# Prefix products of a gated scan: two 64x64 TensorE tiles per token in place of four 32x32 tiles

### What does this kernel compute?

```python
def _L1_attn_b_ref(x, norm_w, W_v, W_a, W_out):
    D, M = 128, 16
    H = D // M
    h = _rmsnorm(x, norm_w)
    v = (h @ W_v.T).reshape(B, T, H, M)
    gate_logits = (h @ W_a.T).reshape(B, T, H, M, M + 1)
    gates = jax.nn.softmax(gate_logits, axis=-1)
    a0 = gates[..., 0]
    A = gates[..., 1:]
    ...
    def step(state, inp):
        At, ut = inp
        new = jnp.einsum('bhij,bhj->bhi', At, state) + ut
        return (new, new)
    ...
    return x + h_out @ W_out.T
```

### What does the change do?

The padded copy has 64 columns per token, written in four passes, one for each head of four; the transposed gates are block diagonal over 64 columns, and a product uses two 64x64 tiles of TensorE where it used four of 32x32. The padded copy has one slot in place of two. The transposed gates have three slots of their own and a fourth in weights that are no longer used, in place of five; the softmaxed gates have three slots in place of four. The order of the steps is another one on all engines but GpSimd.

```diff
-        RAISED_SLOTS, PADDED_SLOTS, TURNED_SLOTS, PRODUCT_BANKS = 4, 2, 5, 3
+        RAISED_SLOTS, PADDED_SLOTS, TURNED_SLOTS, PRODUCT_BANKS, HALF_ROWS = 3, 1, 4, 3, 64
...
+        def g_turned(g, b):
+            if g % TURNED_SLOTS == TURNED_SLOTS - 1:
+                return spent_weights[b].rearrange("p (t c) -> p t c", c=HALF_ROWS)
+            return g_turned_slots[:, g % TURNED_SLOTS, b]
...
         "scalar":
-            "... masked 0, masked 1, exp 2, exp 3, masked 2, ... masked 3, kept.5 0, exp 5, masked 4, kept.1 1, ... kept.8 0, masked 5, kept.4 1, ...
-             kept.13 0, masked 6, kept.8 1, ... kept.10 1, masked 7, kept.1 2, ..."
+            "... masked 0, exp 2, masked 1, exp 3, masked 2, ... masked 3, kept.4 0, exp 5, kept.5 0, masked 4, kept.6 0, kept.1 1, ... kept.15 0,
+             kept.10 1, kept.11 1, masked 5, kept.12 1, kept.13 1, kept.14 1, masked 6, kept.15 1, kept.1 2, pick 0, kept.2 2, kept.3 2, masked 7, ..."
...
# turned (VectorE)
-                    eng.transpose(g_turned[:, g % TURNED_SLOTS]..., g_padded[:, g % PADDED_SLOTS]...)
+                    for b in range(GROUP_BLOCKS):
+                        ins = eng.transpose(g_turned(g, b)..., g_padded[:, g % PADDED_SLOTS, LATER * b:LATER * b + LATER]...)
...
# masked (ScalarE)
-                    for e in range(2):
+                    for e in range(4):
                         out_ = g_padded[:, g % PADDED_SLOTS, :, SCAN_M * e:SCAN_M * e + SCAN_M]...
-                        ins = eng.activation(out_, later, ACT.Copy, scale=parity[:, e:e + 1])
+                        ins = eng.activation(out_, later, ACT.Copy, scale=quarter[:, e:e + 1])
...
# product (TensorE)
-                    quarters = [slice(WIDE * r, WIDE * r + WIDE) for r in range(4)]
-                    for rows in quarters:
+                    halves = [slice(HALF_ROWS * r, HALF_ROWS * r + HALF_ROWS) for r in range(2)]
+                    for rows in halves:
                         eng.matmul(bank_[rows, :, SCAN_M], masks[rows, M_EYE, rows], g_prefix[rows, blocks_of(j), place, SCAN_M], start=True, stop=True)
                     for b in range(TILE_BLOCKS):
                         g, at = 2 * j + b // GROUP_BLOCKS, b % GROUP_BLOCKS
-                        for rows in quarters:
-                            ins = eng.matmul(bank_[rows, b], g_turned[rows, g % TURNED_SLOTS, at, place - 1], g_prefix[rows, TILE_BLOCKS * j + b, place - 1],
+                        for rows in halves:
+                            ins = eng.matmul(bank_[rows, b], g_turned(g, at)[rows, place - 1], g_prefix[rows, TILE_BLOCKS * j + b, place - 1],
                                              start=False, stop=True, skip_group_check=True)
```

More of the change, by code:

```diff
@@ L112, in constants @@
     parity = np.stack([(np.arange(128) // SCAN_M % 2 == e) for e in range(2)], axis=1).astype(np.float32)
-    return {"masks": masks, "window_mask": window.astype(bf16), "causal_mask": causal.astype(bf16), "eye_bf16": np.eye(128).astype(bf16),
+    quarter = np.stack([(np.arange(128) // SCAN_M % 4 == e) for e in range(4)], axis=1).astype(np.float32)
+    return {"masks": masks, "quarter": quarter, "window_mask": window.astype(bf16), "causal_mask": causal.astype(bf16), "eye_bf16": np.eye(128).astype(bf16),
             "before": before.astype(bf16), "rope": rope, "pick": pick, "parity": parity}
@@ L172, in hybrid_layers @@
         gwo = sb("gwo", [128, D])
-        ARENA = 30080
+        ARENA = 30670
         delta_state = sb("delta_state", [128, 128])
@@ L1518, in hybrid_layers @@
         LATER = BLOCK - 1
-        RAISED_SLOTS, PADDED_SLOTS, TURNED_SLOTS, PRODUCT_BANKS = 4, 2, 5, 3
+        RAISED_SLOTS, PADDED_SLOTS, TURNED_SLOTS, PRODUCT_BANKS, HALF_ROWS = 3, 1, 4, 3, 64
         parity = sb("parity", [128, 2])
-        mcv = carve([("e", RAISED_SLOTS * GROUP * CELL), ("padded", PADDED_SLOTS * GROUP_BLOCKS * LATER * WIDE), ("turned", TURNED_SLOTS * GROUP_BLOCKS * LATER * WIDE),
+        quarter = sb("quarter", [128, 4])
+        mcv = carve([("e", RAISED_SLOTS * GROUP * CELL), ("padded", PADDED_SLOTS * GROUP_BLOCKS * LATER * HALF_ROWS), ("turned", (TURNED_SLOTS - 1) * GROUP_BLOCKS * LATER * HALF_ROWS),
                      ("prefix", N * CELL), ("row", BLOCKS * (WIDE + 1)), ("end", BLOCKS * (WIDE + 1)), ("start", BLOCKS * CELL), ("max", RAISED_SLOTS * GROUP),
@@ L1524, in hybrid_layers @@
         ge = mcv(0, "e").rearrange("p (g t c) -> p g t c", g=RAISED_SLOTS, c=CELL)
-        g_padded = mcv(0, "padded").rearrange("p (g t c) -> p g t c", g=PADDED_SLOTS, c=WIDE)
-        g_turned = mcv(0, "turned").rearrange("p (g b t c) -> p g b t c", g=TURNED_SLOTS, b=GROUP_BLOCKS, c=WIDE)
+        g_padded = mcv(0, "padded").rearrange("p (g t c) -> p g t c", g=PADDED_SLOTS, c=HALF_ROWS)
+        g_turned_slots = mcv(0, "turned").rearrange("p (g b t c) -> p g b t c", g=TURNED_SLOTS - 1, b=GROUP_BLOCKS, c=HALF_ROWS)
+        spent_weights = [wqkv.rearrange("p l n -> p (l n)")[:, LATER * HALF_ROWS * n:LATER * HALF_ROWS * n + LATER * HALF_ROWS] for n in range(3)] \
+            + [turnt.rearrange("p l j r d -> p (l j r d)")[:, 0:LATER * HALF_ROWS]]
+        def g_turned(g, b):
+            if g % TURNED_SLOTS == TURNED_SLOTS - 1:
+                return spent_weights[b].rearrange("p (t c) -> p t c", c=HALF_ROWS)
+            return g_turned_slots[:, g % TURNED_SLOTS, b]
         g_prefix = mcv(0, "prefix").rearrange("p (b t c) -> p b t c", b=BLOCKS, c=CELL)
@@ L1542, in hybrid_layers @@
         SCAN_ORDER = {
[13 rows of a table removed]
-            "vector": "max 0, max 1, less 0, less 1, sum 0, sum 1, max 2, less 2, max 3, less 3, sum 2, turned 0, turned 1, sum 3, max 4, less 4, max 5, less 5, "
[3 rows of a table removed]
-                "row 17, step 17, row 18, step 18, row 19, step 19, row 20, step 20, row 21, step 21, row 22, step 22, row 23, step 23, row 24, select 2, add "
-                "0, add 1, step 24, row 25, step 25, row 26, step 26, row 27, step 27, row 28, step 28, row 29, step 29, row 30, step 30, row 31, states 2, "
-                "select 3, weigh 3, states 3, add 2, add 3",
[13 rows of a table added]
+            "vector": "max 0, less 0, max 1, less 1, sum 0, sum 1, max 2, less 2, max 3, turned 0, sum 2, less 3, turned 1, sum 3, max 4, less 4, turned 2, sum 4, "
+                "max 5, less 5, turned 3, sum 5, max 6, less 6, max 7, sum 6, less 7, sum 7, turned 4, step 0, row 1, step 1, row 2, step 2, row 3, step 3, "
+                "row 4, step 4, row 5, step 5, row 6, step 6, turned 5, row 7, step 7, row 8, turned 6, step 8, row 9, step 9, row 10, step 10, row 11, step "
+                "11, select 0, row 12, step 12, row 13, step 13, row 14, turned 7, step 14, row 15, step 15, row 16, states 0, select 1, states 1, step 16, "
+                "row 17, step 17, row 18, step 18, row 19, step 19, row 20, step 20, row 21, step 21, row 22, step 22, row 23, step 23, select 2, row 24, add "
+                "0, add 1, states 2, step 24, row 25, step 25, row 26, step 26, row 27, step 27, row 28, step 28, row 29, step 29, row 30, step 30, row 31, "
+                "add 2, select 3, weigh 3, states 3, add 3",
             "pool": "scaled 0, scaled 1, scaled 2, scaled 3, scaled 4, scaled 5, scaled 6, scaled 7, weigh 0, weigh 1, weigh 2",
@@ L1622, in turned @@
                         done("prefix_product", product_place[(g - TURNED_SLOTS) // 2, LATER])
-                    eng.transpose(g_turned[:, g % TURNED_SLOTS].rearrange("p b t c -> p (b t c)"), g_padded[:, g % PADDED_SLOTS].rearrange("p t c -> p (t c)"))\
-                        .then_inc(signals["gates_turned"], 1)
+                    for b in range(GROUP_BLOCKS):
+                        ins = eng.transpose(g_turned(g, b).rearrange("p t c -> p (t c)"),
+                                            g_padded[:, g % PADDED_SLOTS, LATER * b:LATER * b + LATER].rearrange("p t c -> p (t c)"))
+                    ins.then_inc(signals["gates_turned"], 1)
                 def row(done, b):
@@ L1792, in hybrid_layers @@
                     (fgam[:, 0:1], t["L1_ffn_gamma_h"].unsqueeze(1)), (fgam[:, 1:2], t["L1_ffn_gamma_l"].unsqueeze(1))],
-            "gates": [(gwn[:, :], t["L1_attn_b_norm_w"].unsqueeze(1)), (gwv[:, :], t["gates_v"]), (gwa[:, :], t["gates_a"]), (gwo[:, :], t["gates_wo"]), (parity[:, :], t["parity"])],
+            "gates": [(gwn[:, :], t["L1_attn_b_norm_w"].unsqueeze(1)), (gwv[:, :], t["gates_v"]), (gwa[:, :], t["gates_a"]), (gwo[:, :], t["gates_wo"]), (parity[:, :], t["parity"]), (quarter[:, :], t["quarter"])],
         }
```

### What did one profiled run look like?

The page is one execution under the profiler, slowest core; times in us unless marked ns, Lnnn a source line. Parts: engine busy times, 40 slices in busy tenths (PEclk is TensorE's granted clock), DMA queues, the critical chain, the costliest instruction groups (busy, mean ns, idle before and its releaser), DMA issues.

```text
span 875.1 us, 19196 instructions; the slowest of 8 cores (867.6 to 875.1 us)
## 1 busy us (share of the span) xinstructions
PE 542.8 (62%) x7840; PEld 410.3 (47%) x7852; DVE 583.7 (67%) x1411; ACT 388.8 (44%) x939; POOL 181.8 (21%) x201
## 2 busy tenths in 40 slices
PE   4899667775776568767758995531366555452511
PEld 2799435643562246635734674330365454441410
DVE  4996589959863697589665664687488133127786
ACT  2222256544550265356435663784053321121982
POOL 4462362023201431062110000000142202220000
PEclk9999667988796678989986998655577555555655
DMA  7430000000000000000000000000000000000000
GB/s 173 134 107 1 1 0 1 2 0 1 1 1 0 0 1 2 1 1 1 1 0 1 1 2 1 0 0 0 1 1 4 5 4 4 4 4 1 0 1 12
DMA packets 12606, 10.49 MB, mean 12 GB/s; under 512 B 6519, under 2 KB 11238, under 8 KB 12390
## 3 DMA queue, kind: packets, MB, share of 16 engines
q1 hardware_dynamic: 12518, 9.26, 4.0%
HBM read 9.00 MB, written 0.26 MB: 11 GB/s over the span
## 4 chain that ended last, share of the span: by engine, by line
PE 37%; DVE 32%; ACT 15%; issue 12%; POOL 1%; DMA 1%; SPq 0%; DVEq 0%; POOLq 0%; ACTq 0%
ACT arena L1472 7%; PE P L1739 6%; PE P L472 5%; PE P L1334 3%; ACT arena L742 3%; PE P L1719 3%; PE P L1320 3%; PE P L881 2%; DVE small L607 2%; DVE arena L602 2%; DVE arena L628 2%; DVE small L638 2%; DVE arena L601 1%; PE P L889 1%; DVE arena L613 1%
## 5 line engine op out<-in xcount | busy, mean ns | idle before, releaser
L1739 PE MATMUL P<-arena 32*32 32x17 f32 x3840 | 63.3, 207 | 47.1 <-issue 46.9
L1739 PEld LDWEIGHTS P<-arena 32*32 32x32 f32 x3840 | 58.7, 145 | 48.0 <-issue 47.9
L1428 DVE TENSOR_SCALAR_CACHE_REDUCE arena<-arena,route 1x512 f32<-1x512 f32 x90 | 66.0, 733 | 3.2
L1472 ACT ACTIVATE arena<-arena,phase_bias 1x512 f32<-1x512 f32 x98 | 60.9, 706 | 11.3 <-DVE arena L1423 11.2
L1682 ACT ACTIVATE arena<-P 128x136 f32<-128x136 f32 x60 | 17.3, 288 | 97.1 <-PE P L1739 97.1
L229 POOL TENSOR_TENSOR small<-small,minus_half 128x4 f32<-128x4 f32 x11 | 11.1, 1012 | 224.5 <-DVE small L940 216.2
L472 PE MATMUL P<-arena 128*128 128x128 f32 (+1 forms) x448 | 53.5, 277 | 5.0 <-issue 3.1
L472 PEld LDWEIGHTS P<-arena 128*128 128x128 f32 x448 | 51.7, 192 | 6.8 <-issue 4.7
L742 ACT ACTIVATE arena<-P,small 128x128 f32<-128x128 f32 x128 | 45.0, 382 | 5.4 <-DVE small L638 5.2
L1040 PE MATMUL P<-masks,arena 128*128 128x128 f32 x40 | 10.2, 403 | 56.4 <-DVE arena L979 29.6
L1250 ACT ACTIVATE arena<-P,small 128x128 f32<-128x128 f32 (+3 forms) x64 | 30.1, 524 | 19.8 <-DVE small L1177 19.8
(11 more groups left out here) (328 smaller groups left out, 1625.0 us busy)
## 6 DMA issues: line engine op xcount, KB each, us to landing
wqkv<-in_L_ffn_wqkv SPq DMA_DIRECT2D x1, 1536.0 KB
gwa<-in_gates_a SPq DMA_DIRECT2D x1, 1088.0 KB, 5.0
turnt<-in_rope SPq DMA_DIRECT2D x2, 512.0 KB, 8.1
masks<-in_masks SPq DMA_DIRECT2D x1, 896.0 KB, 7.7
w<-in_L_ffn_w SPq DMA_DIRECT2D x1, 682.0 KB
wwo<-in_L_ffn_wo SPq DMA_DIRECT2D x1, 512.0 KB
fw<-in_routed_w SPq DMA_DIRECT2D x1, 320.0 KB
x<-in_x SPq DMA_DIRECT2D x1, 256.0 KB, 3.2
```

The costliest lines, as they stand in the source:

```text
L1428: link(eng.tensor_scalar(clipped[:, t % 2, :], raised[:, done % PHASE, :], 1.0 if t == 0 else route[:, SUM:SUM + 1], 0.0, ALU.min, ALU.add ...
L1472: eng.activation(raised[:, done % PHASE, :], less_base[:, :], ACT.Exp, bias=phase_bias[0:1, t:t + 1]).then_inc(scaled, 1)
L1739: ins = eng.matmul(bank_[rows, b], g_turned[rows, g % TURNED_SLOTS, at, place - 1], g_prefix[rows, TILE_BLOCKS * j + b, place - 1], start= ...
```

### What were the times without the change?

| what | value |
|---|---|
| median of 3 runs | 879.41 us |
| profiled execution, its own time | 876.87 us |
| its span on the slowest core | 875.1 us |
| first gate projection of the scan starts | 623.57 us |
| first product starts | 654.14 us |
| slices of 10 us from 680 to 790 us: granted TensorE clock | 0.50 |
| TensorE busy from 750 to 760 us | 5.82 us of 10 |
| VectorE busy from 650 to 660 us | 9.97 us of 10 |
| "masked" L1675, of ScalarE | 16 instructions, 1086 ns each |
| "kept" L1682, of ScalarE | 60 instructions, 288 ns each |

### Faster or slower?

The kernel now needs 1.3% more time.

| | before | after |
|---|---|---|
| median | 877.60 us (4 runs, 875.38 to 880.02) | 888.09 us (4 runs, 887.13 to 889.73) |
| ratio, 95% interval | | 1.0130 (1.0097 to 1.0162) |
| span of the profiled execution, slowest core | 875.1 us | 886.2 us |
| instructions | 19196 | 14921 |
| first product starts | 654.1 us | 659.6 us |

Runs in which the cores of a die show a lower granted clock and a longer time are left out of every figure (one of the ten runs of the third experiment, at 901.75 us).

A forecast was written before the change was run, and what follows sets the result against it. TensorE was taken as bound mostly by instruction delivery, about 2.14 us a product. At 1.4 us a product, less added preparation, the scan would end near 771 us instead of 797, a gain of 26: 853 us, range 838 to 868.

The forecast's parts named there:

- That the products were held by instruction delivery: Scan products, about 670 to 785 us: pauses of some 2 us per 128 records, 47 us in all, about 2.14 us a product.
- 36 records in place of 72 would end the pauses: Products on TensorE: halving the records to 36 a product lets instruction delivery allow 1.07 us a product.
- The price of a 64x64 record: Products on TensorE: 41 ns a record at a clock of 0.50, or 1.4 us a product.
- That a denser stream might lift the clock: Products on TensorE: less than 1.4 us a product if the denser stream lifts the clock; no size given.
- That a product is worth its throughput everywhere: Scan products: 1.4 us each at the clock of 0.50; the 23 from product.1 of tile 3 on take 25 to 33 us.
- the 3 us given to a single chain at the end: End of the scan: a single chain of products adds 3 us after the 23 products.
- The delay by preparation: Start of the scan: 17 us more each on ScalarE and VectorE; tile 0 starts some 4 us later, mask 5 behind 21 copies.
- the first product of the last tile at 727 us: Scan, product.1 of tile 3: placed at about 727 us, with 23 products from it on.
- The way to the other side: Products: 2 us pauses stay atop dearer records, 2.0 us a product; with later start and added preparation 886 us; slower, chance 0.04.

The follow-up runs named there:

- the third experiment: The kernel before with only the changed kernel's order of steps on all engines: 879.85 us (9 runs), ratio 1.0015 to the kernel before.

### Why was the prediction wrong?

I forecast 853 us, a gain of 26; the kernel took 888.1 us against 877.6.

The main cause of the loss is the preparation: each group's masked copies on ScalarE went from two to four (4.05 us a group in place of 2.08), and its transposes on VectorE doubled likewise. With large tiles and half of those copies and transposes left out the kernel took 877.5 us, with all of them 888.1 us: 10.6 us. With the tiles put back to 32x32 and the wide preparation kept it took 889.4 us. The large tiles themselves are worth 1.3 us with the full preparation and 2.4 us with the lesser one, which the intervals don't tell from nothing. So the forecast has two faults: the gain wasn't there, because a 64x64 record cost more than I had put, and the preparation, which I had subtracted from it, was all that was left.

Point by point:

- That the products were held by instruction delivery, and that 36 records in place of 72 would end the pauses: right. The "issue" time ahead of the products went from 47 us to 0, and came back with any kernel of 72 records that executes quickly. The pauses came after every 128 or so records with their weight loads, 3.8 us apart, each ended 1.2 to 1.6 us after an instruction packet of 16 KB had landed, and the kernel after has 17 instruction packets fewer (62 to 45) for 4275 instructions fewer. The Trainium skill, page "Runtime: NRT & Kernel Launch", section "Instruction fetch mechanics", says that instructions are refilled in blocks of 256, and that the cost is mostly hidden: the traces agree on the block and not on the hiding, which failed for about 2 us of every 3.8.
- The price of a 64x64 record, estimated at 41 ns from "loaded columns plus twice the moving columns, shared among tiles side by side": this step failed, and took the gain with it. Measured is 53.8 ns (1.72 us for 32), so a product takes 1.92 us where 1.4 was forecast. With large tiles and no more copies and transposes than before the kernel took 877.5 us against 877.6, no gain at all. The rule had fitted the 128-column projections by accident. Their 5.85 us for 36 records run over both levels of the clock, and the mean of 162 ns is neither price. The kernel before shows them apart, the first line at a granted clock of 0.50 and the second at 1.00 (the chain from 648 to 652 us and from 667 to 668.5 us alone: start, length, what):

```profile
647.80 4.27 PE P L1719 x20
666.99 1.56 PE P L1719 x14
```

That is 213 ns at 0.50 and 111 ns at 1.00, where the rule gives 320 and 160. At 0.50 one tile alone takes 53 ns a record with 32 columns and 107 ns with 64; four small tiles in turn share the first (13.6 ns), two large ones the second (53.8 ns). The moving columns, which the rule counts twice, don't show: with 8 or 17 of them, records of one 64x64 tile start 107 ns apart. With the loaded columns halved at 64 rows (tiles of 64x32) the record was back at 13.6 ns. The Trainium skill, page "TensorE: Matmul & The Clock Gate", section "LDWEIGHTS (loading the stationary operand)", says that a weight load is priced by its columns and not by the contraction size; that run agrees.
- That a denser stream might lift the clock: it didn't. From 690 to 710 us TensorE was busy 20.00 of 20 us at a granted clock of 0.50. At the higher level, up to 684.6 us, the same product took 1.05 us.
- That a product is worth its throughput everywhere: this step was missing a case, apart from the 3 us given to a single chain at the end. Where one tile of tokens is alone, each product waits for its own copy. A large one then takes 2.49 us against 2.25 us for a small one (in the kernel before, given the new order of steps alone); where two alternate it takes 1.92 against 2.16 us. Between that kernel and large tiles with half the preparation, 9.9 us won where tiles alternate stand against 5.3 us lost where one is alone and 2.3 us lost at the start.
- The delay by preparation was mis-sized in its path and not in its start. I gave the start 4 us; the first product came 5.5 us later (659.6 against 654.1, 0.8 us of it from a later start of the scan). But the second product came 8.3 us later (663.6 against 655.3): it needs ScalarE's copy of the first, and that copy waited behind a group's four. Three more groups of copies stand in the path of a lone tile of tokens, where a step of 2.49 us becomes 4.13, 4.9 us in all. With half the copies these three steps were hidden.
- The two together: I put the first product of the last tile at 727 us, and it came at 748.4. With large tiles and half the preparation it came at 737.7, so 10.7 of the 21.4 us come without any added preparation. From it on I gave 28 to 36 us to the last product's copy; it took 48.5 us, most of its products at 1.92 us and the last ones at 2.49.
- The way to the other side was named with 886 us, but by pauses that stay on top of dearer records. There were none; the time came out near it by other causes.

### What carries over to other kernels?

When an engine pauses because its instructions arrive late, cutting their number helps only down to the point where execution fills the interval: price the larger instruction first, at the clock that the stretch really has, and both in a dense stream and alone in its chain. A larger tile that needs zero padding moves its price to the engines that write the padding; look whether those engines also copy results that the next step waits for. Small tiles must be addressed in turn: the same multiplications sorted by tile cost 48 us more with small tiles and 60 us more with large ones. A mean over a stretch in which the clock changed is no price of an instruction: 162 ns stood here for 213 and 111.

### What did the runs show of the hardware that I had not expected?

- At the clock of 0.50 a float32 record with 17 moving columns takes 13.6 ns with four tiles of 32x32 or of 64x32 in turn, and 53.8 ns with two of 64x64. Half the number of records was dearer by a factor of two in all: 0.87 us for the 64 small records of a product, 1.72 us for the 32 large ones.
- Records that follow each other on one tile start 53 ns apart with 32 loaded columns, 107 ns with 64 and 213 ns with 128, all at 0.50: 1.67 ns for each loaded column, shared among the tiles in turn. The records with 128 have 128 moving columns too and the others 17 or 8, so from 17 up the moving columns weren't tried apart.
- A stream of 64x64 records without a gap kept the lower clock for 20 us and more, while a granted clock of 0.95 shows in the 5 us after the 128-column projections. What in the work decides this wasn't tried.
